# Last stage: the first layer of the quantized network as two rounded one-pass products instead of one f32 product

**Profiler page.** One profiled execution on the slowest core, in us unless ns is written; L12 is line 12 of the kernel. 1 busy time (PEld: TensorE's weight loads), 2 busy tenths in 40 slices (PEclk: granted clock), 3 DMA queues, 4 the chain that ended last, 5 costly groups with the idle time before them and its releaser, 6 DMA issues.

```text
span 1179.2 us, 27131 instructions
## 1 busy us (share of the span) xinstructions
PE 1070.0 (91%) x9568; PEld 799.7 (68%) x9568; DVE 716.8 (61%) x1742; ACT 432.4 (37%) x919; POOL 450.4 (38%) x881
## 2 busy tenths in 40 slices
PE   3678888887989999999979999999999999998996
PEld 2345555554669788888766777777777777775775
DVE  2668898885176344444345666666666666666753
ACT  1155666665342223232443222222232323320364
POOL 3156777766461444533142222221222222201364
PEclk7679999998679999999989999999999999998999
DMA  4766334441320211122200000000000000000001
GB/s 110 155 139 134 85 82 86 79 86 54 79 72 1 81 53 53 52 54 51 97 19 10 10 10 11 11 12 4 8 11 11 11 11 10 10 2 1 1 28 45
DMA packets 56708, 54.21 MB, mean 46 GB/s; under 512 B 8255, under 2 KB 47551, under 8 KB 56583
## 3 DMA queue, kind: packets, MB, share of 16 engines
q1 hardware_dynamic: 46074, 38.95, 13.9%
q0 software_dynamic: 4320, 8.86, 3.1%
q10 hardware_dynamic: 6192, 4.74, 1.6%
HBM read 36.96 MB, written 15.56 MB: 45 GB/s over the span
## 4 chain that ended last, share of the span: by engine, by line
PE 77%; DVE 10%; DMA 5%; issue 4%; ACT 2%; POOL 1%; SPq 0%; DVEq 0%; ACTq 0%; POOLq 0%
PE bank L1021 9%; PE bank L1043 9%; PE bank L1066 8%; PE bank L957 6%; PE bank L1093 5%; PE bank L1028 5%; PE bank L1071 4%; PE bank L934 4%; DVE nm L1226 4%; PE bank L723 3%; PE bank L944 3%; PE bank L1140 2%; PE bank L1150 2%; DMA maxscr<-nmt 2%; PE bank L932 2%
## 5 line engine op out<-in xcount | busy, mean ns | idle before, releaser
L1532 DVE TENSOR_TENSOR ET<-bank,dtab 128x512 f32<-128x512 f32 x192 | 128.3, 683 | 93.4 <-PE bank L1043 93.0
L1226 DVE TENSOR_REDUCE nm<-bank 128x2 f32<-128x512 f32 (+1 forms) x192 | 123.2, 683 | 50.0 <-PE bank L684 49.1
L1721 ACT ACTIVATE ET<-bank 128x512 f32<-128x512 f32 x192 | 110.3, 597 | 93.8 <-PE bank L703 92.4
L1021 PE MATMUL bank<-xt,wqkv 128*128 128x256 f32 x768 | 122.9, 302 | 11.3 <-POOL xt L2120 5.2
L1021 PEld LDWEIGHTS bank<-xt,wqkv 128*128 128x128 f32 x768 | 101.3, 196 | 36.0 <-issue 18.9
L1857 ACT ACTIVATE arenaB<-bank 128x512 f32<-128x512 f32 x62 | 37.1, 598 | 226.1 <-PE bank L1071 181.6
L1043 PE MATMUL bank<-arenaA 64*128 64x128 f32 (+1 forms) x1024 | 113.4, 352 | 5.6 <-DVE ET L1532 5.6
L2057 POOL DMA_INDIRECT spare<-x,idx x71 | 67.4, 949 | 114.2 <-PE bank L922 93.2
L1066 PE MATMUL bank<-ET,arenaC 128*64 128x256 f32 (+1 forms) x1024 | 99.5, 338 | 0.0
L1043 PEld LDWEIGHTS bank<-arenaA 64*128 64x128 f32 x1024 | 77.2, 191 | 29.2 <-issue 13.8
L1868 ACT ACTIVATE arenaA<-bank,bq 128x256 f32<-128x256 f32 x128 | 60.8, 475 | 97.2 <-PE bank L1021 97.2
(11 more groups left out here) (223 smaller groups left out, 2202.2 us busy)
## 6 DMA issues: line engine op xcount, KB each, us to landing
scr<-arenaC SPq DMA_DIRECT2D x16, 384.0 KB, 3.0
arenaA<-scr SPq DMA_DIRECT2D x32, 192.0 KB
y<-spare SPq DMA_DIRECT2D x71, 64.0 KB
arenaA<-scr SPq DMA_DIRECT2D x32, 128.0 KB
w<-in_w ACTq DMA_DIRECT2D x16, 256.0 KB, 5.1
arenaC<-in_xT SPq DMA_DIRECT2D x16, 128.0 KB, 2.8
arenaA<-scr SPq DMA_DIRECT2D x32, 64.0 KB
x<-X SPq DMA_DIRECT2D x4, 512.0 KB, 5.4
```

The costliest lines, as they stand in the source:

```text
L1021: last = nc.tensor.matmul(ps[:, k * S:(k + 1) * S], wqkv[v][:, k, j * P:(j + 1) * P], x[:, u, :], start=(n == 0), stop=(n == 2))
L1226: nc.vector.tensor_reduce(out, bank[2 + i % 2][:, :].rearrange("p (h k) -> p h k", k=keys), axis=AX.X, op=ALU.max, negate=True).then_inc(m ...
L1532: nc.vector.tensor_tensor(ET3[:, j, :].rearrange("p (h q) -> p h q", h=shape[1]), bank[2 + j % 2][:, :].rearrange("p (h q) -> p h q", h=sh ...
L1721: nc.scalar.activation(ET[:, 3 * g + u, :], bank[i % 2][:, :], ACT.Exp, scale=DK0 ** -0.5).then_inc(exp_done, 1)
```

**Timings so far.**

- time, median of 3 runs: 1180.06 us (1172.24 to 1183.55)
- profiled execution: its own time / its span: 1181.08 / 1179.2 us
- TensorE busy: 1070.0 us (91%)
- VectorE / ScalarE / GpSimd busy: 716.8 / 432.4 / 450.4 us
- chain that ended last: PE 77%, DVE 10%, DMA 5%, issue 4%
- L1140 (`up4`), share of that chain: 2%
- L1150 (`down4`), share of that chain: 2%

**Task.**

```python
h = (x - mu) * jax.lax.rsqrt(var + EPS) * ln_gamma + ln_beta
w1 = _dequant(fc1_q, fc1_scales, G)      # (q - 128) * scales, 128 x 512, one scale per column
y = jax.nn.silu(h.reshape(-1, H) @ w1 + fc1_bias)
w2 = _dequant(fc2_q, fc2_scales, G)      # 512 x 128
z = y @ w2 + fc2_bias
x = _layernorm(x + residual_plus_half_z)  # residual + 0.5 * z, then a layer norm
```

**Patch.** The first layer's weights stay whole numbers (`q - 128`) in a rounded type (`F32R`), which TensorE multiplies in one pass. The tokens are split in two rounded parts: ScalarE writes `gamma * x` rounded (`hT[0]`), VectorE writes the remainder (`hT[1]`, `fine_tokens`), and `up4` adds two products. The scale of each column goes into SiLU's `scale`. Beta leaves the tokens: `turn_beta` multiplies it by the weights once, `fold_beta` adds the result, scaled, to the bias. The order of the three engines around blocks 0 to 2 and in the steady part changes with it.

```diff
-        f1 = sb("f1", [P, HID])
+        f1 = sb("f1", [P, HID], F32R)
...
-        hT = piece4(2 * BLK).rearrange("p (r t) -> p r t", r=2)
+        hT = [wqkv[u][:, 0, :].rearrange("p (r t) -> p r t", r=2) for u in range(2)]
...
+            def turn_beta():
+                pe.wait_ge(sacc_done, NBLK)
+                pe.wait_ge(w3_in, 14 * 16)
+                pe.wait_ge(deq_step, 4)
+                for c in range(HC):
+                    last = nc.tensor.matmul(bank[7][:, c:c + 1], f1[:, c * P:(c + 1) * P].bitcast(F32), bet[:, :],
+                                            start=True, stop=True)
+                last.then_inc(beta_step, 1)
...
             cosformer(Batch(-1, 2))
+            turn_beta()
...
             def transpose4(n):
                 pe.wait_ge(h_done, n + 1)
-                wait(pe, hT_copied, n)
+                wait(pe, hT_fine, n)
...
                     wait(pe, silu_done, n * HC + c - 3)
-                    nc.tensor.matmul(bank[c][:, :], f1[:, c * P:(c + 1) * P], hT[:, n % 2, :],
-                                     start=True, stop=True).then_inc(up4_ready, 1)
+                    nc.tensor.matmul(bank[c][:, :], f1[:, c * P:(c + 1) * P], hT[0][:, n % 2, :], start=True, stop=False)
+                pe.wait_ge(hT_fine, n + 1)
+                for c in range(HC):
+                    nc.tensor.matmul(bank[c][:, :], f1[:, c * P:(c + 1) * P], hT[1][:, n % 2, :],
+                                     start=False, stop=True).then_inc(up4_ready, 1)
...
             transpose4(0)
             weigh3(last_b, 2)
+            transpose4(1)
             up4(0)
             weigh3(last_b, 3)
-            transpose4(1)
             up4(1)
             spread3(last_b, 0)
-            pe.wait_ge(hT_copied, 2)
+            pe.wait_ge(hT_fine, 2)
             spread3(last_b, 1)
...
             down4(0, 1)
+            pe.wait_ge(att3_done, last_b.count(HG, HG))
+            transpose4(2)
             out_project3(last_b)
-            transpose4(2)
...
+            def fold_beta():
+                dve.wait_ge(beta_step, 1)
+                nc.vector.tensor_tensor(beta1[:, 0, :], bank[7][:, 0:HC], fs1[:, :], op=ALU.mult).then_inc(beta_step, 1)
+                dve.wait_ge(beta_step, 2)
+                nc.vector.tensor_tensor(beta1[:, 1, :], beta1[:, 0, :], fb1[:, :], op=ALU.add).then_inc(beta_step, 1)
+
             before_values()
+            fold_beta()
...
+            def fine_tokens(n):
+                dve.wait_ge(hT_copied, n + 1)
+                nc.vector.scalar_tensor_tensor(hT[1][:, n % 2, :], bank[7][:, :], gam[:, 0:1],
+                                               hT[0][:, n % 2, :].bitcast(F32), op0=ALU.mult, op1=ALU.subtract
+                                               ).then_inc(hT_fine, 1)
...
             apply3(last_b.plus(-1))
+            fine_tokens(0)
             moments(2)
+            fine_tokens(1)
             invert3(last_b, 0)
             invert3(last_b, 1)
             apply_pre(2)
...
             residual4(0)
+            fine_tokens(2)
             apply_pre(3)
             moments(4)
             residual3(last_b)
+            fine_tokens(3)
+            apply_pre(4)
             residual4(1)
             apply3(last_b)
-            apply_pre(4)
             moments(5)
+            fine_tokens(4)
+            apply_pre(5)
             residual4(2)
             dve.wait_ge(xn3_done, B)
-            apply_pre(5)
             moments(6)
+            fine_tokens(5)
+            apply_pre(6)
             residual4(3)
-            apply_pre(6)
             moments(7)
+            fine_tokens(6)
+            apply_pre(7)
             residual4(4)
-            apply_pre(7)
+            fine_tokens(7)
...
                     nc.scalar.activation(yT[:, n % 2, c, :], bank[c][:, :], ACT.Silu,
-                                         bias=fb1[:, c:c + 1]).then_inc(silu_done, 1)
+                                         bias=beta1[:, 1, c:c + 1], scale=fs1[:, c:c + 1]).then_inc(silu_done, 1)
...
-                nc.scalar.activation(hT[:, n % 2, :], bank[7][:, :], ACT.Identity,
-                                     bias=bet[:, :], scale=gam[:, :]).then_inc(hT_copied, 1)
+                nc.scalar.activation(hT[0][:, n % 2, :], bank[7][:, :], ACT.Identity,
+                                     bias=none[:, :], scale=gam[:, :]).then_inc(hT_copied, 1)
...
             copy_tokens4(0)
             copy_num(last_b, 2)
+            copy_tokens4(1)
             act.wait_ge(s3_ready, UNITS * B)
+            act.wait_ge(beta_step, 3)
             activations(0)
             copy_num(last_b, 3)
-            copy_tokens4(1)
             activations(1)
             copy_tokens4(2)
             for n in range(2, NBLK + 2):
                 if n < NBLK:
                     activations(n)
-                apply_last(n - 2)
                 if n + 1 < NBLK:
                     copy_tokens4(n + 1)
+                apply_last(n - 2)
```

More of the change, by code:

```diff
@@ L253, in build @@
         ones3 = sb("ones3", [P, HG, 32])
-        f1 = sb("f1", [P, HID])
+        f1 = sb("f1", [P, HID], F32R)
         f2 = sb("f2", [P, HC, D])
         fb1 = sb("fb1", [P, HC])
+        fs1 = sb("fs1", [P, HC])
+        beta1 = sb("beta1", [P, 2, HC])
+        none = sb("none", [P, 1])
         fb2 = sb("fb2", [P, D])
@@ L262, in build @@
         fq = pieceC4(2 * HID, I32).rearrange("p (a n) -> p a n", a=2)
-        fs = pieceC4(2 * HID).rearrange("p (a n) -> p a n", a=2)
+        fs = pieceC4(HID)
         fd = pieceC4(2 * HID).rearrange("p (a n) -> p a n", a=2)
@@ L496, in build @@
         hT_copied = sem("hT_copied")
+        hT_fine = sem("hT_fine")
+        beta_step = sem("beta_step")
         up4_ready = sem("up4_ready")
@@ L568, in _ @@
             over_heads(sp, step)
-            for dst, name in ((bq, "bq"), (bk, "bk"), (dtab, "dtab"), (fb1, "fb1"), (gam, "gam"), (bet, "bet")):
+            for dst, name in ((bq, "bq"), (bk, "bk"), (dtab, "dtab"), (fb1, "fb1"), (fs1, "fs1"), (gam, "gam"), (bet, "bet")):
                 sp.dma_start(dst[:, :], t[name]).then_inc(w3_in, 16)
@@ L601, in _ @@
                          t["fc2_q"].rearrange("(c p) n -> p c n", p=P)).then_inc(fq_in, 16)
-            sp.dma_start(fs[:, 0, :], t["fc1_scales"].partition_broadcast(P)).then_inc(fq_in, 16)
-            sp.dma_start(fs[:, 1, :], t["fc2_scales"].partition_broadcast(P)).then_inc(fq_in, 16)
+            sp.dma_start(fs, t["fc2_scales"].partition_broadcast(P)).then_inc(fq_in, 16)
             for k in range(TILES):
@@ L1197, in _ @@
             nc.vector.memset(epsc[:, :], EPS)
+            nc.vector.memset(none[:, :], 0.0)
             nc.vector.memset(mhalf[:, :], -0.5).then_inc(consts, 1)
@@ L1504, in before_values @@
                 fine_weight(2, wv, wv_fine)
-                dve.wait_ge(w3_in, 13 * 16)
+                dve.wait_ge(w3_in, 14 * 16)
                 dve.wait_ge(spread_in, 16)
@@ L1838, in _ @@
                 shared_gelu(n)
-            act.wait_ge(w3_in, 13 * 16)
+            act.wait_ge(w3_in, 14 * 16)
             for k, w in enumerate((wq, wk, wv)):
@@ L2043, in dequantise @@
             def dequantise():
-                pool.wait_ge(fq_in, 64)
+                pool.wait_ge(fq_in, 48)
                 for a in range(2):
@@ L2047, in dequantise @@
                     pool.wait_ge(deq_step, 2 * a + 1)
-                    w = f1[:, :] if a == 0 else f2[:, :, :].rearrange("p c n -> p (c n)")
-                    nc.gpsimd.tensor_tensor(w, fd[:, a], fs[:, a], op=ALU.mult).then_inc(deq_step, 1)
+                    if a == 0:
+                        nc.gpsimd.tensor_copy(f1[:, :], fd[:, 0]).then_inc(deq_step, 1)
+                    else:
+                        nc.gpsimd.tensor_tensor(f2[:, :, :].rearrange("p c n -> p (c n)"), fd[:, 1], fs,
+                                                op=ALU.mult).then_inc(deq_step, 1)
             for q in range(4):
@@ L2229, in layout @@
         "bv": i["L1_attn_bv"], "bo": i["L1_attn_bo"],
-        "fc1_q": i["L1_ffn_fc1_q"], "fc2_q": i["L1_ffn_fc2_q"], "fc1_scales": i["L1_ffn_fc1_scales"].reshape(-1),
+        "fc1_q": i["L1_ffn_fc1_q"], "fc2_q": i["L1_ffn_fc2_q"], "fs1": i["L1_ffn_fc1_scales"].reshape(HC, P).T,
         "fc2_scales": i["L1_ffn_fc2_scales"].reshape(-1), "fb1": i["L1_ffn_fc1_bias"].reshape(HC, P).T,
```

**Estimate beforehand.** The prediction took TensorE to bound the last stage: 7 us off blocks 2 to 7, 0.8 from a hidden token copy and 0 to 1 from the stage's start make 8 us, giving 1172 us, range 1163 to 1180.

**Effect.** The kernel needs nearly the same time, 0.45% less.

The changed kernel takes 1174.99 us (median of 20 runs, 1169.39 to 1182.85), the kernel before 1182.22 us (20 runs beside them). The medians differ by 7.2 us. The ratio of the two sets of runs is put at 0.9955, with a 95% interval of 0.9938 to 0.9972: 5.3 us faster, 3.3 to 7.3.

The account below looks back on a forecast made before the run.

Parts of the forecast that it names:

- the steady blocks: Last stage, blocks 2 to 7: cheaper first-layer products take 1.2 us off each block, 7 us in all.
- hidden token copy: Last stage: transposing block 2 ahead of the output projection hides one token copy, about 0.8 us.
- The price of a rounded product: First layer: 0.23 to 0.30 us per pass of 512 columns, so 1.84 to 2.4 us a block instead of 3.44.
- The stall before the second transpose: Blocks 0 and 1: waiting for block 0's fine tokens costs 3.3 us, eating those blocks' 2 to 3 us gain.
- The turn of beta: Ahead of the attention stage: multiplying beta by the weights costs some tenths of a us.
- The strongest other side: Last stage: VectorE's order holds TensorE up 1.5 us more a block, the 3.3 us stall lowers the clock: 1184 us.

**Why the forecast of the time held, and which steps missed.**

The forecast was 1172 us, 8 less than the 1180.06 known then, nearly all of it from the steady blocks (7) and a hidden token copy (0.8). Measured: 1174.99 us against 1182.22, 7.2 less by the medians and 5.3 by the ratio. The forecast range, 1163 to 1180, holds it. That the sum came so near is in part luck: all 8 us were forecast in the last stage, which gained 3.2 in the profiles. The rest lies ahead of it, where only a small cost was forecast.

**The main cause of the outcome.** The products do become as cheap as hoped: two rounded products of 512 columns at 0.23 us each stand in for one f32 product of 0.86, 1.6 us a block, 12.8 us over eight blocks. Only 3.2 us of the 84.6 us stage are gained. From block 2 on, three blocks gain 1.6 each (7.45 to 5.86 us), then two lose 0.5 each (7.95), and the last gains 1.0. The two lose because VectorE's normalisation of a block (`apply_pre`) and GpSimd's doubling of the residual (`twice`) are released by the same GpSimd result. They run side by side, and the normalisation takes 2.91 us instead of 1.11. VectorE then comes from one residual to the next in 8.09, 7.97 and 7.96 us, and the three fast blocks are a lead that TensorE uses up. With a single wait added, so that the doubling starts after the normalisation, that took 1.11 us, TensorE kept 5.86 us a block, and the kernel took 1168.56 us. In the entry (from the last but one output projection to block 2) the gain is lost to TensorE's wait for the fine tokens and to the lower clock behind it.

It is the order that came with the change, and not its products, that brings the two together. In the kernel before, VectorE normalised a block after a residual, when the doubling had just ended (1138.64 against 1137.90 us), in 1.08 us; the change put the normalisation first. With f32 products in the new order it took up to 2.91 us as well, and so it did without the pass for the fine tokens. The rounded products in the old order were not tried.

**The price of a rounded product**, taken as 0.23 to 0.30 us from two earlier stages: 0.23. **The hidden token copy**, 0.8 us: it came, the wait of 0.87 us before the first layer of block 2 is gone.

**The steady blocks.** The forecast added up VectorE's busy time (5.45 + 0.69 = 6.1 us a block) against TensorE's 5.9 to 6.4, and took "1.2 us a block off blocks 2 to 7". This is the step that failed. The 5.45 was itself read too high: it came from 10 us that also held work of the attention stage, and from one residual to the next (1136.65 to 1144.10) VectorE was busy 4.32 us. And its busy sum was never the bound: with its added pass and the fine products left out altogether, its round still took 7.96 us. What bounds the late blocks is a loop over two engines that no share of busy time shows: residual and moments, three microseconds of GpSimd's small operations, `apply_pre`, the next residual. With f32 products in the new order it went round in 7.96 us too and cost nothing, as TensorE took 7.44 us a block and its lead lasted to the end. With the doubling put behind `apply_pre` there is no collision; the doubling itself then stands in the loop, which takes 6.55. The forecast's 1.2 is too low for the first three blocks and has the wrong sign for the next two; the sum, 7 forecast and 5.07 for the whole middle (from the first layer of block 2 to the residual of block 7), hides both.

**The stall before the second transpose**, forecast as 3.3 us from the normalisation of 2.40 us in the attention stage plus a pass of 0.69: 3.40, with VectorE's pass for the fine tokens of block 0 named as the last wait. Its length was right, its cost was not. The forecast took the 2.40 us as the price of the normalisation, but that too was VectorE held up by the doubling; with the doubling of block 0 also put behind it, it took 0.60 and the stall 1.60. And the stall carries a second bill, of which the forecast spoke only in its slower case: the granted clock fell to 0.64 and 0.51 for some 4 us, 1.5 us on the first layer of block 0. So the entry, which should have given up to 1.8 us, cost 1.80. TensorE also stood 1.6 us before the products that spread the attention's reciprocals: VectorE could make these only after attention products that now ended later, 16.1 us into the entry instead of 12.4.

**The turn of beta**, forecast at some tenths: its products took TensorE 1.19 us ahead of the attention stage, and VectorE's two small operations 0.16 each. What of it shows in the time was not measured.

**The strongest other side**, 1184 us by VectorE's order holding TensorE up and by a lower clock: both mechanisms appeared, at two blocks and at one place, too little to turn the sign.

**Why the two hold each other up.** The Trainium skill, page "SBUF — State Buffer" (section "SBUF: two separate sides"), says that VectorE and GpSimd share one pair of ports, which is locked for a whole instruction, so that whichever comes second waits; this applies to VectorE's operations in a two-port mode, or with two SBUF inputs against a GpSimd operation that reads SBUF. This case fits it, though the profile does not name the mode: GpSimd's two operations kept their 1.04 and 1.27 us in either case. VectorE's first f32 `tensor_scalar` from SBUF to SBUF took 1.05 us and ended with the first of them (1139.92 against 1139.85), its second took 1.42 and ended with the second (1141.27 against 1141.19), and its last two took 0.34 each.

**What stays open.** The stage gained 3.2 us in the traces, the runs 5.3 (3.3 to 7.3), and with the single wait added the ratio says 13.7 (10.0 to 17.4) where the stage gained 7.4. The rest lies ahead of the stage. In the profiled pair the changed kernel reached the stage 4.5 us earlier, 2.1 of them already at the first expert product (395.1 against 393.0 us). But one profile says little here: the five kernels with the new order, which differ only inside the stage, reached it between 1085.9 and 1092.6 us, and the kernel before at 1094.6. Between 1060 and 1090 us the granted clock was 0.83 in the one profile of the kernel before and 0.89 to 0.94 in these five. Whether the change has a part in that was not tried.

**What to carry to other kernels.**

When the busiest engine is relieved, the next bound need not be the engine with the next larger busy sum. It can be a loop across engines; follow one block from result to result over every engine and compare that with the new period. Where one result releases both VectorE and GpSimd, ask what they do next to SBUF: putting the short operation on the loop first, by a wait on the other engine, gave back 4.2 us here without taking any work away. Before taking a duration from a row as the price of an operation, compare it with the same operation elsewhere: 2.40 us for two instructions whose like took 0.57 was a collision, not a price. And when a change moves operations as well as replacing them, price the new order by itself.

**What the runs showed of the hardware.**

- An f32 `tensor_scalar` of VectorE beside GpSimd's `tensor_tensor` of 512 columns: 2.91 us for four of 128 columns instead of 1.11, and 2.40 for two instead of 0.60. GpSimd's operations took no longer. VectorE's `scalar_tensor_tensor` with one operand in PSUM was not held: in the kernel before, one of 128x512 took 0.69 us beside GpSimd's L2136, as it did alone.

```profile
1136.63 1.27 POOL L2136 TENSOR_TENSOR XT<-XT,wqkvf 128x512 f32<-128x512 f32 x1
1136.65 0.69 DVE L1650 SCALAR_TENSOR_TENSOR XT<-bank,XT 128x512 f32<-128x512 f32 x1 [2.48 <-PE bank L1150]
```

- A TensorE wait of 3.40 us was followed by some 4 us at a granted clock of 0.64 and 0.51; after a wait of 1.60 us at the same place it stayed at 1.00. The Trainium skill, page "TensorE: Matmul & The Clock Gate" (section "What's actually happening") says that the lower clock is the default state and that activity releases it; these two waits agree with it. The length of one wait does not settle it: without the fine tokens the clock also fell to 0.50 (1100 to 1102 us) behind a wait of only 1.40 us, before which TensorE had worked in short pieces (busy 1.64 and 0.60 us of the two stretches of 2 us ahead).
- Small GpSimd operations are dear in a loop: the power of 128x4 values took 1.01 us, and there were two of them in each round.
